# Attention stage of a graph layer: turned output product, scales taken ahead of the query angles, divisions in three parts, values scaled in PSUM

## The diff under test

The output product is turned: the sums of keys and values become the stationary operand (64 columns for each head, the two heads in the two column halves of the array) and the query features are the moving one, 500 or 250 nodes wide. One bank receives the numerators of both heads, another the denominators, each repeated over 64 rows, for which the sum of keys is copied 64 times. The output thus comes out with the values on partitions, and the transposes are gone. The scale of the queries is made for all nodes by four products with a block of ones and four exponentials, in front of the query angles, in the tile that later holds the output. The division becomes five VectorE operations on 128 x 500 (or 250) elements, in the pieces ("d", chunk, 1 to 3), which the plans put between other steps. The scaled values are written in their own PSUM bank and no longer in a buffer of the remainders. In the last pass the products of chunk 1 go to two other banks.

```diff
--- before.py
+++ after.py
...
-        kv = sb("a_kv", [P, 2, NF, DV], F32)
+
+        kv = sb("a_kv", [P, 2, NF, 2 * DH], F32)
         kvt = vt[0:DV, 0:4 * M].rearrange("v (h n) -> v h n", h=2)
-        ob = sb("a_o", [TR, 4, P], F32)
         ot = sb("a_ot", [P, N], F32)
         es = sb("a_exp", [TR, 2, NT, 2], F32)
-        zt = sb("a_z", [TR, 4, 4], F32)
         ident = sb("a_ident", [P, P], F32)
         hsel = sb("a_hsel", [P, 2], F32)
+        hones = sb("a_hones", [P, P], F32)
...
-        Q_PLAN = [[("p", 1, 0, 0, 12), ("n", 0)],
-                  [("p", 1, 0, 12, MM), ("p", 1, 1, 0, 12)],
-                  [("p", 1, 1, 12, 18), ("out", 0, 0), ("p", 1, 1, 18, MM), ("p", 1, 2, 0, 12), ("out", 0, 1),
-                   ("p", 1, 2, 12, MM)],
-                  [("n", 1), ("p", 2, 0, 0, MM), ("o", 0), ("w", 1)],
-                  [("p", 2, 1, 0, 8), ("out", 1, 0), ("p", 2, 1, 8, 16), ("out", 1, 1), ("p", 2, 1, 16, MM)],
-                  [("p", 2, 2, 0, 12), ("o", 1), ("w", 0)],
-                  [("v", 0), ("out", 2, 0), ("p", 2, 2, 12, MM), ("v", 1), ("out", 2, 1), ("k",), ("v", 2), ("o", 2),
-                   ("w", 2)]]
-
-        LAST_Q = [[("n", 0)],
-                  [("wo", 0)],
-                  [("out", 0, 0), ("wo", 1)],
-                  [("out", 0, 1), ("wo", 2)],
-                  [("o", 0), ("out", 1, 0), ("wo", 3)],
-                  [("out", 1, 1), ("wo", 4), ("wo", 5)],
-                  [("o", 1), ("out", 2, 0), ("out", 2, 1), ("wo", 6), ("wo", 7), ("o", 2)]]
+
+        T_COLS = [(0, 500), (500, 250), (750, 250), (1000, 250)]
+        T_DONE = (1, 3, 4)
+
+        T_ALL = [("t", n) for n in range(4)]
+        Q_PLAN = [[("p", 1, 0, 0, 12)],
+                  [("p", 1, 0, 12, MM), ("out", 0, 0), ("p", 1, 1, 0, 12)],
+                  [("p", 1, 1, 12, MM), ("out", 0, 1), ("d", 0, 1), ("d", 0, 2), ("p", 1, 2, 0, MM)],
+                  [("d", 0, 3), ("n", 1), ("p", 2, 0, 0, 12), ("out", 1, 0), ("p", 2, 0, 12, MM), ("w", 1)],
+                  [("p", 2, 1, 0, 12), ("out", 1, 1), ("d", 1, 1), ("d", 1, 2), ("p", 2, 1, 12, MM)],
+                  [("d", 1, 3), ("v", 0), ("p", 2, 2, 0, MM), ("out", 2, 0), ("w", 0)],
+                  [("v", 1), ("out", 2, 1), ("d", 2, 1), ("k",), ("v", 2), ("d", 2, 2), ("d", 2, 3), ("w", 2)]]
+
+        LAST_Q = [[],
+                  [("out", 0, 0), ("wo", 0)],
+                  [("out", 0, 1), ("d", 0, 1), ("d", 0, 2)],
+                  [("out", 1, 0), ("d", 0, 3), ("wo", 1), ("wo", 2)],
+                  [("out", 1, 1), ("d", 1, 1), ("d", 1, 2)],
+                  [("out", 2, 0), ("d", 1, 3), ("wo", 3), ("wo", 4)],
+                  [("out", 2, 1), ("d", 2, 1), ("d", 2, 2), ("d", 2, 3), ("wo", 5), ("wo", 6), ("wo", 7)]]
...
+                elif kind == "t":
+                    n = piece[1]
+                    o, size = T_COLS[n]
+                    if n == 0:
                         act.wait_ge(s_st, (j + 1) * 16)
-                    bank = filled(act, j, piece)
-                    nc.scalar.activation(ot[:, o:o + size], bank[:, 0:size], ACT.Copy).then_inc(s_ot, 1)
+                        act.wait_ge(s_fea, j * NE + FS + THR + 1)
+                        bank = fea[THR % 3]
+                    else:
+                        bank = filled(act, j, piece)
+                    nc.scalar.activation(ot[:, o:o + size], bank[:, 0:size], ACT.Exp, bias=c_ln[:, 0:1], scale=-0.5
+                                         ).then_inc(s_qsc, 1)
...
+                for piece in T_ALL:
+                    read(j, piece)
+                for i in range(7):
+                    if i < 6:
+                        for n in (2 * i, 2 * i + 1):
+                            rounded(j, NT + n, P, chunk(i // 2)[1])
+                        if i == 0:
+                            act.wait_ge(s_kl, j * NT + NT)
+                        q_sincos(2 * i)
+                        q_sincos(2 * i + 1)
+                    for piece in (LAST_Q if last else Q_PLAN)[i]:
+                        if piece[0] == "k":
+                            for n in range(2):
+                                rounded(j + 1, n, TR, 512)
+                        elif piece[0] not in ("out", "d"):
+                            read(j, piece)
...
-                    raw = rb[c % 2][0:TR, 0:nt * P].rearrange("p (t h d) -> p t h d", t=nt, h=2)
-                    nc.vector.tensor_tensor(raw, bank[0:TR, 0:nt * P].rearrange("p (t h d) -> p t h d", t=nt, h=2),
-                                            es[:, 1, t0:t0 + nt, :].unsqueeze(3).broadcast_to([TR, nt, 2, DH]),
+                    raw = bank[0:TR, 0:nt * P].rearrange("p (t h d) -> p t h d", t=nt, h=2)
+                    nc.vector.tensor_tensor(raw, raw, es[:, 1, t0:t0 + nt, :].unsqueeze(3).broadcast_to([TR, nt, 2, DH]),
                                             ALU.mult).then_inc(s_vs, 1)
                     dve.wait_ge(s_vs, n)
                     nc.vector.tensor_copy(vh[:, t0:t0 + nt, :, 0:DH], raw).then_inc(s_vh, 1)
...
-                def scaled(c, h):
-
-                    t0, nt = CH[c]
-                    prod = acc[h][0:TR, 0:nt * DV].rearrange("p (t v) -> p t v", v=DV)
-                    scale = es[:, 0, t0:t0 + nt, h]
-                    first = (2 * c + h) * 4
-                    dve.wait_ge(s_out, j * 6 + 6 + 2 * c + h + 1)
-                    nc.vector.tensor_tensor(zt[:, 0, 0:nt], prod[:, :, DH], scale, ALU.mult).then_inc(s_z, 1)
-                    dve.wait_ge(s_z, j * 24 + first + 1)
-                    nc.vector.tensor_scalar(zt[:, 1, 0:nt], zt[:, 0, 0:nt], Z_MIN, None, ALU.max).then_inc(s_z, 1)
-                    dve.wait_ge(s_z, j * 24 + first + 2)
-                    nc.vector.reciprocal(zt[:, 2, 0:nt], zt[:, 1, 0:nt]).then_inc(s_z, 1)
-                    dve.wait_ge(s_z, j * 24 + first + 3)
-                    nc.vector.tensor_tensor(zt[:, 3, 0:nt], zt[:, 2, 0:nt], scale, ALU.mult).then_inc(s_z, 1)
-                    dve.wait_ge(s_z, j * 24 + first + 4)
-                    nc.vector.tensor_tensor(ob[:, 0:nt, DH * h:DH * h + DH], prod[:, :, 0:DH],
-                                            zt[:, 3, 0:nt].unsqueeze(2).broadcast_to([TR, nt, DH]),
-                                            ALU.mult).then_inc(s_norm, 1)
+                def divided(c, part):
+
+                    o, size = chunk(c)
+                    banks = product_banks(j, c)
+                    num, den, scale = banks[0][:, 0:size], banks[1][:, 0:size], ot[:, o:o + size]
+                    done = j * 12 + 4 * c
+                    if part == 1:
+                        dve.wait_ge(s_out, j * 6 + 6 + 2 * c + 2)
+                        dve.wait_ge(s_qsc, j * 4 + 4 + T_DONE[c])
+                        nc.vector.tensor_tensor(den, den, scale, ALU.mult).then_inc(s_z, 1)
+                        dve.wait_ge(s_z, done + 1)
+                        nc.vector.tensor_scalar(den, den, Z_MIN, None, ALU.max).then_inc(s_z, 1)
+                    elif part == 2:
+                        dve.wait_ge(s_z, done + 2)
+                        nc.vector.reciprocal(den, den).then_inc(s_z, 1)
+                    else:
+                        dve.wait_ge(s_z, done + 3)
+                        nc.vector.tensor_tensor(scale, den, scale, ALU.mult).then_inc(s_z, 1)
+                        dve.wait_ge(s_z, done + 4)
+                        nc.vector.tensor_tensor(scale, num, scale, ALU.mult).then_inc(s_ot, 1)
...
-                            ins = nc.vector.tensor_copy(kv[:, h, :, :].rearrange("p f v -> p (f v)"),
-                                                        acc[h][:, 0:NF * DV])
+                            sums = acc[h][:, 0:NF * DV].rearrange("p (f v) -> p f v", v=DV)
+                            nc.vector.tensor_copy(kv[:, h, :, 0:DH], sums[:, :, 0:DH])
+                            ins = nc.vector.tensor_copy(kv[:, h, :, DH:2 * DH],
+                                                        sums[:, :, DH:DV].broadcast_to([P, NF, DH]))
...
+                if kind == "t":
+                    n = piece[1]
+                    o, size = T_COLS[n]
+                    if n == 0:
+                        free_fea(j, THR)
+                        bank = fea[THR % 3]
+                        pe.wait_ge(s_sq[0], j * 3 + 3)
+                    else:
+                        free(j, use(j, piece))
+                        bank = gen[use(j, piece) % 3]
+                    nc.tensor.matmul(bank[:, 0:size], hones[:, :], sq[:, o:o + size], start=True, stop=True
+                                     ).then_inc(s_fea if n == 0 else s_gen, 1)
...
-                    pe.wait_ge(s_norm, j * 6 + 6 + 2 * c + 2)
-                    for i in range(CH[c][1]):
-                        ins = nc.tensor.transpose(bank[:, i * TR:(i + 1) * TR], ob[:, i, :], ident[0:TR, 0:TR])
-                    ins.then_inc(s_gen, 1)
...
-                            pe.wait_ge(s_norm, j * 6 + 6)
+                            pe.wait_ge(s_ot, j * 3 + 3)
...
```

(125 more changed lines are left out.)

7 lines of the change are left out of this document (removed).

## The program it belongs to

```python
def _phi(x, rf, m):
    norms_sq = jnp.sum(x * x, axis=-1, keepdims=True)
    proj = jnp.einsum('bhtd,md->bhtm', x, rf)
    scale = jnp.exp(-norms_sq * 0.5) / math.sqrt(m)
    return jnp.concatenate([jnp.cos(proj), jnp.sin(proj)], axis=-1) * scale
...
Qf = _phi(Q, rf, m)
Kf = _phi(K, rf, m)
KV = jnp.einsum('bhnd,bhnv->bhdv', Kf, V)
QKV = jnp.einsum('bhnd,bhdv->bhnv', Qf, KV)
K_sum = jnp.sum(Kf, axis=2)
Z = jnp.maximum(jnp.einsum('bhnd,bhd->bhn', Qf, K_sum)[..., None], 1e-06)
out = (QKV / Z).transpose(0, 2, 1, 3).reshape(B, T, D)
return out @ wo.T
```

## Where the time went without the edit

| | |
|---|---|
| median of 3 runs | 1600.78 us (1598.2 to 1608.25) |
| profiled execution | 1602.33 us, span 1600.6 us |
| PE busy | 1400.6 us (88%) |
| DVE busy | 980.1 us (61%) |
| ACT busy | 719.3 us (45%) |
| granted TensorE clock, mean | 0.924 |
| output product, L1255, whole kernel | 162.0 us on PE, 1280 records |
| one pass of the loop | about 98.8 us: the transpose L1174 of chunk 0 starts at 840.80 and again at 939.56 us |
| 818.7 to 893.8 us (75.1 us, inside two passes) | PE busy 71.93, DVE 46.42, ACT 41.28 us, clock 0.95 |

### One profiled run, no edit

The page is one execution under the profiler, slowest core; times in us unless marked ns, Lnnn a source line. Parts: engine busy times, 40 slices in busy tenths (PEclk is TensorE's granted clock), DMA queues, the critical chain, the costliest instruction groups (busy, mean ns, idle before and its releaser), DMA issues. The chain is left out here.

```text
span 1600.6 us, 28858 instructions
## 1 busy us (share of the span) xinstructions
PE 1400.6 (88%) x9668; PEld 1113.4 (70%) x9669; DVE 980.1 (61%) x1946; ACT 719.3 (45%) x1112; POOL 146.6 (9%) x254
## 2 busy tenths in 40 slices
PE   1998988878999999999899999998869986799993
PEld 1776766666877868778687786876748875566662
DVE  6777767749366394663936739367355656655553
ACT  3333232246555465564555645546410006554453
POOL 4443443400000000000000000000010000000000
PEclk9999999989999999999999999898569997899997
DMA  4212124140010010100101001020144546122121
GB/s 144 84 66 98 61 93 145 66 146 27 1 56 0 13 42 0 55 0 13 42 0 55 0 13 42 0 91 16 55 148 137 163 147 260 43 84 80 62 67 51
DMA packets 50743, 106.88 MB, mean 67 GB/s; under 512 B 16562, under 2 KB 31154, under 8 KB 50324
## 3 DMA queue, kind: packets, MB, share of 16 engines
q1 hardware_dynamic: 50708, 106.43, 19.7%
HBM read 74.17 MB, written 32.25 MB: 66 GB/s over the span
## 5 line engine op out<-in xcount | busy, mean ns | idle before, releaser
L1158 PE MATMUL a_psg<-a_x,a_wt 128*128 128x500 f32 (+1 forms) x1728 | 391.2, 375 | 9.8 <-DVE a_x L1000 4.6
L1158 PEld LDWEIGHTS a_psg<-a_x,a_wt 128*128 128x128 f32 x1728 | 301.7, 200 | 75.6 <-issue 21.1
L872 ACT ACTIVATE a_qf<-a_r 125x512 f32<-125x512 f32 (+2 forms) x176 | 103.0, 585 | 177.2 <-PE a_psa L1255 114.5
L1255 PEld LDWEIGHTS a_psa<-a_kv,a_qf 128*125 128x125 f32 x1280 | 161.3, 207 | 9.1 <-issue 7.4
L1255 PE MATMUL a_psa<-a_kv,a_qf 128*125 128x65 f32 x1280 | 162.0, 289 | 4.8 <-ACT a_qf L873 4.8
L409 DVE TENSOR_SCALAR n_ohs<-n_iotas,n_edget 125x1256 bf16<-125x1256 int16 x236 | 130.7, 554 | 44.8 <-issue 29.9
L1024 DVE SCALAR_TENSOR_TENSOR a_r<-a_u,a_psf 125x512 f32<-125x512 f32 (+2 forms) x176 | 110.3, 627 | 53.2 <-ACT a_u L861 51.8
L861 ACT ACTIVATE a_u<-a_psf,a_cround 125x512 f32<-125x512 f32 (+2 forms) x176 | 107.5, 643 | 63.3 <-PE a_psf L1198 39.7
L496 PE MATMUL n_psa<-n_ohd,n_ohs 125*128 125x75 bf16 x2320 | 105.0, 204 | 24.9 <-DVE n_ohd L412 18.8
L1499 PE MATMUL o_pso<-a_x,o_oh 128*125 128x512 f32 x480 | 117.3, 404 | 5.7 <-DVE o_oh L1417 5.7
L873 ACT ACTIVATE a_qf<-a_u,a_cquarter 125x512 f32<-125x512 f32 (+2 forms) x176 | 117.2, 666 | 0.0
(11 more groups left out here) (266 smaller groups left out, 2106.3 us busy)
## 6 DMA issues: line engine op xcount, KB each, us to landing
a_x<-at_scr SPq DMA_DIRECT2D x12, 625.0 KB, 8.8
at_scr<-n_at SPq DMA_DIRECT2D x50, 125.0 KB, 1.9
n_xin<-in_x_dram SPq DMA_DIRECT2D x12, 512.0 KB, 4.3
o_x<-in_x_dram SPq DMA_DIRECT2D x12, 512.0 KB, 4.0
a_x<-x_scr SPq DMA_DIRECT2D x12, 512.0 KB, 4.2
o_of<-o_scr SPq DMA_DIRECT2D x12, 500.0 KB, 6.0
y_scr<-n_y SPq DMA_DIRECT2D x10, 512.0 KB, 2.7
a_wraw<-in_wk_dram SPq DMA_DIRECT2D x10, 512.0 KB, 3.3
```

The lines of the kernel that those rows point to most:

```text
L872: nc.scalar.activation(sin_out, rb[n % 2][0:rows, 0:size], ACT.Sin, scale=-TWO_PI)
L1158: ins = nc.tensor.matmul(bank[:, 0:size], wt[:, m, pw, k, :], xa[:, px, k, o:o + size], start=(n == 0), stop=(n == MM - 1))
L1255: ins = nc.tensor.matmul(acc[h][0:TR, i * DV:(i + 1) * DV], qf[:, h, f, i * TR:(i + 1) * TR], kv[:, h, f, :], start=(f == 0), stop=(f == N ...
```

## Forecast, written ahead of the run

TensorE was taken as the bound of the attention passes, with waits for VectorE where passes meet. A loss of 1.8 us a pass, 14 us over eight, less some 7 us in the last pass, gave 1608 us, range 1575 to 1650.

## Timing with the edit

About level: a run takes 0.41% less time than it did.

The kernel after takes 1595.51 us (median of 20 runs, 1592.27 to 1602.61) beside 1601.6 us for the kernel before (20 runs): a ratio of 0.9959, 95% interval 0.9946 to 0.9972. It is 0.4% faster, and the difference is clear of the noise. The profiled execution has a span of 1595.8 us beside 1600.6 us.

What follows compares the result with a forecast made beforehand.

Steps and rivals of the forecast that it cites:

- less some 7 us that the last pass may win: Last attention pass: a gain of some 7 us, taken off the 14 us lost over eight passes.
- The turned product gains nothing itself: Output product of 500 nodes: 8 x 0.42 + 0.25 = 3.6 us turned, against 3.61 us before, so no gain.
- The rival in which halves do not overlap: Output products: if column halves do not overlap, every product doubles and the time is near 1725 us; no separate chance given.
- 0.8 us of waiting for the last square: Before the query scales: TensorE waits about 0.8 us for ScalarE's last copy and square.
- The reciprocal: Division on VectorE: 6.2 ns a column, so about 3.2 us for 500 columns.
- The work that VectorE gets: VectorE in each attention pass: some 8 us more work, most of it hidden.
- The turn of the pass: Where passes meet: VectorE work ahead of the first key features makes TensorE's wait grow from 0.75 to about 5 us.
- The net of a pass: Each attention pass: -3.2 (transposes and their wait gone) + 0.8 + 4.2 = 1.8 us lost.
- 1.6 us of transposes: Each attention pass: the transposes go, saving about 1.6 us, 0.43 us of it the last.
- The strongest rival of the prediction: Turn of the pass: VectorE's chain hides, 2.4 us a pass gained, 1575 to 1580 us; faster overall had chance 0.32.

## Afterwards

### Why the prediction was right or wrong

The prediction was 1608 us, a loss of 0.4%; measured was a gain of 0.4% (1595.5 beside 1601.6 us). The time lay inside the range and within 1%, but on the other side of no change, and two of the terms that it was added up from missed.

**The main cause of the outcome** is the last pass. From its first transposes to the output stage it fell from 68.3 to 55.1 us, 13.2 us, and this outweighs what the loop loses (3.6 us in the profiled executions, about 6 us in the mean of all traces of the two loops). Before, TensorE ran that stretch at the lower clock throughout (granted clock 0.50), and a whole output product took 6.8 to 7.0 us in place of 3.6. With 40 useless matmuls added there and nothing else changed, the old kernel's stretch fell to 58.4 us and the kernel to 0.9947 of its time. With such matmuls in the new kernel it fell from 55.1 to 52.6 us. So about 7.4 us of the 13.2 are clock, and about 5.8 are the new form, to a microsecond or two, since the added matmuls take time themselves and the clock was still 0.84 and 0.91 with them. The form's part depends on the second pair of product banks: with one pair the stretch was 6.0 us longer and the gain of the whole kernel was gone (0.9993, interval 0.9976 to 1.0011).

**The step that failed** is first of all the term "less some 7 us that the last pass may win". It measured 13.2 us. It had no row of the last pass behind it, where a product took 6.96 us; the page's slices of the clock had shown the place (the digits 8, 5 and 6 for the three slices from 1080 to 1200 us), and were not used. With 13.2 us in its place the same sum gives about 1602 us, no change, so this term alone does not account for the gain. The second term that failed is the loss of 1.8 us a pass, told below: over seven passes it comes to 12.6 us, and 3.6 us were lost in the profiled executions.

**The turned product gains nothing itself: right.** 3.6 us were worked out, from halves that run side by side and an fp32 record at twice the fp32r time, 0.42 us, with 0.25 us of switching; 3.57 us measured. The product with the block of ones gives 0.45 us for an fp32 record of 500 columns on the whole array, and eight such lengths are 3.6 us by themselves: the record was put slightly too short, and nothing is left for the switching, so that two small errors cancel. The rival in which halves do not overlap (1725 us) is out.

**0.8 us of waiting for the last square: right**, 0.83 us. The reciprocal was put at 3.2 us and took 3.29 us, from two rows of 4 and 20 columns. The work that VectorE gets was put at 8 us a pass and was 9.9 us (413.26 us busy before, 482.36 us after, over seven passes); it hid all the same, but for the waits below.

**The turn of the pass: right in size, only in part in mechanism.** A wait of about 5 us was expected before the first key product. There were 4.22 us, and 0.28 us or nothing before that product, the large one before a projection piece whose permission waits for the scaled values in PSUM. Both come from the same queue on VectorE. Taking the first wait away moved it to the key product and made it 6.02 us (102.4 us a pass in place of 99.95, the kernel at 1.0047 of the time before); taking 1.3 us out of the queue behind the values gave about 0.3 us a pass. A further wait, 0.61 us for the division before the product of chunk 2, had not been expected.

**The net of a pass: right in sign, too large.** +1.8 us was forecast, +1.2 us measured (98.7 to 99.95 us). In a pass of 98.71 us before and one of 99.93 us after, TensorE's waits grew from 3.6 to 5.9 us, by 2.3 us where 3.4 us had been forecast (-1.6 + 0.8 + 4.2). The wait at the turn grew by 3.5 us and not by 4.2; the division before the product of chunk 2 added 0.6 us; and small waits of before that the sum had left out went too, 1.0 us together (0.42 us for ScalarE's features, 0.23 us behind the transpose, 0.37 us of the 0.61 us for later key features). TensorE's work fell by 1.0 us (95.0 to 94.0 us busy) where 1.6 us of transposes had been counted. And the clock was low less often over the seven passes (mean 0.97 after, 0.95 before), which the sum did not have: with it they lost 3.6 us in the profiled executions.

The strongest rival of the prediction (the chain at the turn hides, 1575 to 1580 us) did not come true either: the gain arose elsewhere.

### What to carry to other kernels

A pass written out without the work that fills the loop is another kernel, and has to be read by itself: durations taken from the loop were wrong there by a factor of two. Read the granted clock of such a tail first; where it is at the lower level while an engine waits, matmuls that do nothing can be worth as much as a rewrite (here a ratio of 0.9947 beside 0.9959), and the form with wide moving operands kept the clock better than the one with many weight loads (0.73 beside 0.50 in the last Q part; which of its properties did it was not separated). And before taking a wait away, look at what else leaves the same engine's queue: if a second path is as long, the wait only moves, and returns larger because the work that stood behind it now runs ahead of it. A slow clock behind a wait costs nothing while other data are awaited anyway, and costs time once it falls on the work that everything waits for: here the first key product started 64.9 us into the pass whether the slow stretch lay ahead of it or not, and what followed took 0.9 us longer where it lay behind.

### What the runs showed of the hardware that had not been expected

Being busy did not bring the clock back: in the last pass of before, products of 32 records with 65 columns kept PE busy for 6.96 us and 6.98 us at the granted clock 0.50, while a turned product of 16 records with 500 columns began at the same clock and had it back before it ended (6.16 us, and the two after it took 3.57 us each). The Trainium skill (TensorE: Matmul & The Clock Gate, What's actually happening) says that activity releases the throttle. These rows agree for the wide product; with the narrow ones PE was busy and the clock stayed low, and the runs do not settle why. In the loop, where projections of 500 columns stand around the same narrow products, they took 3.61 us.

Nor did being busy keep the clock up. In the kernel before it fell at 1106 us, at the start of the last Q part, with PE busy up to the fall (window view: length, then busy time of PE and PEld first, the granted clock third from the end):

```profile
1105.00:1106.00 1.00, 1.00 (x11) 1.00 (x11) 1.00 (x3) 0.72 (x2) 0.00 (x0) 1.00 0.00 0
1106.00:1107.00 1.00, 1.00 (x12) 1.00 (x12) 0.96 (x3) 0.05 (x1) 0.00 (x0) 0.81 0.00 0
1107.00:1108.00 1.00, 0.87 (x7) 0.71 (x7) 0.97 (x3) 1.00 (x2) 0.00 (x0) 0.50 0.00 0
```

Behind the same instructions the kernel with 40 added matmuls kept the clock at 1.00 there, and what made the difference is open.

A wide reciprocal costs 6.6 ns a column (3291 ns for 500), and two column halves with plain fp32 ran fully side by side.
